# An attention block in 48 steps: when VectorE finishes g, and in which ticks y is transposed and split

**Profile.** How to read it: one execution, slowest core, us unless ns; L and a number is a source line. 1 busy time by engine, 2 the same in 40 slices (tenths; PEclk the granted TensorE clock), 3 DMA queues, 4 the chain that set the end, 5 groups by cost and what they waited for, 6 DMA issues and landing times.

```text
span 1413.5 us, 23612 instructions
## 1 busy us (share of the span) xinstructions
PE 1304.2 (92%) x7632; PEld 1234.9 (87%) x7632; DVE 1034.2 (73%) x2266; ACT 893.7 (63%) x2024; POOL 800.4 (57%) x616
## 2 busy tenths in 40 slices
PE   8789998999989999899999999999998999999996
PEld 7689988999888998899988999888998899888986
DVE  6766787767876688677877778777777866877772
ACT  4466666666666576666666667576666666676664
POOL 2266573665646666466664666456574665734444
PEclk9899999999999999999999999999999999999998
DMA  5555546555365544764457445565556555555443
GB/s 152 145 132 148 142 137 171 152 160 153 106 196 155 170 116 122 199 181 124 133 138 210 135 135 152 146 177 148 144 147 176 148 154 142 148 165 140 121 117 96
DMA packets 140825, 209.84 MB, mean 148 GB/s; under 512 B 29088, under 2 KB 85408, under 8 KB 140704
## 3 DMA queue, kind: packets, MB, share of 16 engines
q1 hardware_dynamic: 108512, 160.78, 41.7%
q10 hardware_dynamic: 32192, 47.54, 11.1%
HBM read 57.21 MB, written 37.75 MB: 67 GB/s over the span
## 4 chain that ended last, share of the span: by engine, by line
PE 37%; DVE 21%; SPq 16%; POOL 14%; issue 5%; DMA 4%; ACT 4%; ACTq 0%; POOLq 0%; DVEq 0%
SPq L277 15%; DVE quads L787 9%; DVE prob L758 7%; POOL pt_lo L402 7%; PE ps_s L423 6%; PE ps_s L425 6%; PE ps_s L424 6%; PE ps_y L423 4%; PE ps_y L425 4%; PE ps_y L424 4%; PE ps_s L431 3%; POOL phi_lo L384 3%; DMA prob<-quads 2%; POOL x_hi L360 2%; PE ps_t L545 2%
## 5 line engine op out<-in xcount | busy, mean ns | idle before, releaser
L402 POOL TENSOR_TENSOR pt_lo<-prob,pt_hi 128x512 fp32r<-128x512 f32 x432 | 555.3, 1291 | 509.3 <-ACT pt_hi L698 508.4
L758 DVE TENSOR_SCALAR_CACHE_REDUCE prob<-ps_s 128x768 f32<-128x768 f32 x432 | 406.2, 945 | 192.7 <-PE ps_s L425 118.2
L698 ACT ACTIVATE pt_hi<-prob 128x512 fp32r<-128x512 f32 x432 | 272.5, 631 | 241.4 <-DMA prob<-quads 122.1
L622 ACT ACTIVATE prob<-prob,neg_max 128x768 f32<-128x768 f32 x432 | 404.8, 937 | 9.5 <-DVE neg_max L764 7.8
L423 PE MATMUL ps_y<-pt_hi,g 128*128 128x384 f32 x864 | 333.3, 386 | 52.8 <-POOL pt_lo L402 30.6
L423 PE MATMUL ps_s<-phi_hi,th_hi 128*128 128x384 f32 x864 | 301.8, 349 | 23.3 <-DVE g_stage L738 13.0
L694 ACT ACTIVATE pt_hi<-ps_t 128x256 fp32r<-128x256 f32 x432 | 165.5, 383 | 214.8 <-PE ps_t L545 203.2
L425 PE MATMUL ps_y<-pt_hi,g 128*128 128x384 f32 x864 | 296.5, 343 | 0.0
L424 PE MATMUL ps_y<-pt_lo,g 128*128 128x384 f32 x864 | 295.7, 342 | 0.0
L425 PE MATMUL ps_s<-phi_hi,th_lo 128*128 128x384 f32 x864 | 293.2, 339 | 0.0
L424 PE MATMUL ps_s<-phi_lo,th_hi 128*128 128x384 f32 x864 | 292.3, 338 | 0.0
(11 more groups left out here) (90 smaller groups left out, 1321.1 us busy)
## 6 DMA issues: line engine op xcount, KB each, us to landing
prob<-quads SPq DMA_DIRECT2D x1152, 72.0 KB, 2.1
prob<-quads ACTq DMA_DIRECT2D x384, 72.0 KB, 2.2
xc<-x SPq DMA_DIRECT2D x48, 384.0 KB, 5.0
g_rows<-g_stage SPq DMA_DIRECT2D x48, 384.0 KB, 3.9
g<-g_rows SPq DMA_DIRECT2D x48, 384.0 KB, 5.5
res<-x SPq DMA_DIRECT2D x48, 384.0 KB, 3.8
out<-res ACTq DMA_DIRECT2D x47, 384.0 KB, 4.4
out<-res ACTq DMA_DIRECT2D x2, 192.0 KB, 1.8
```

Source lines behind the costliest of these rows:

```text
L402: nc.gpsimd.tensor_tensor(ring_moved(pt_lo, k), moved_pair(s, k), ring_moved(pt_hi, k).bitcast(F32), ALU.subtract).then_inc(lo0_ready, 1)
L622: nc.scalar.activation(prob[:, s % 2, q, cols], prob[:, s % 2, q, cols], ACT.Exp, bias=neg_max[:, s % 2, q:q + 1], accum_out=part_sum[:, s ...
L698: nc.scalar.activation(ring_moved(pt_hi, k), moved_pair(s, k), ACT.Copy).then_inc(hi0_ready, 1)
L758: nc.vector.tensor_scalar(prob[:, s % 2, q, part * 2 * UNIT:(part + 1) * 2 * UNIT].rearrange("p (u c) -> p u c", u=2), ps_s[:, at:at + 2, ...
```

**Starting point.**

| what | value |
|---|---|
| median of three runs | 1411.87 us (1408.96 to 1414.72) |
| the profiled execution: its time, its span | 1415.28 us, 1413.5 us |
| PE busy, share of the span | 1304.2 us, 92% |
| DVE busy | 1034.2 us, 73% |
| ACT busy | 893.7 us, 63% |
| POOL busy | 800.4 us, 57% |
| chain that ended last: PE, DVE, SPq, POOL | 37%, 21%, 16%, 14% |
| of it SPq L277 (SyncE issuing squares) | 15% |
| granted clock of TensorE | 0.99 |

**Task.**

```python
x_theta = conv1x1(x, w1, b1)                  # 128 channels
x_phi = conv1x1(x, w2, b2)
x_g = conv1x1(x, w3, b3)
x_g = x_g.reshape(B, -1, C_MID)               # (8, 2304, 128)
x_theta = x_theta.reshape(B, -1, C_MID)
x_phi = x_phi.reshape(B, C_MID, -1)           # (8, 128, 2304)
att = jnp.einsum('bnc,bcm->bnm', x_theta, x_phi)
att = jax.nn.softmax(att, axis=-1)            # 2304 x 2304
y = jnp.einsum('bnm,bmc->bnc', att, x_g)
y = y.reshape(B, C_MID, H, W)
return x + conv1x1(y, w4, b4)
```

**Modification.** In tick 0 VectorE completes g ahead of the wait for GpSimd (`lo0_ready`) and of the first copy of scores, instead of behind both. The transposes of y move from tick 5 to tick 8 (TensorE), its rounding from tick 6 to 9 (ScalarE), its rest from tick 7 to 10 (VectorE). ScalarE's eight squares were issued one a tick in ticks 10 to 17, with a wait ahead of the first until VectorE has transposed all spans; now two are issued in tick 11, with that wait, and one a tick in ticks 12 to 17.

```diff
-    T_SUM, T_YT, T_TURN, T_HI, T_LO, T_OUT, T_STORE = 2, LAG, LAG + 1, LAG + 2, LAG + 3, (T_PROJ, T_PROJ + 3), 1
+    T_SUM, T_YT, T_TURN, T_HI, T_LO, T_OUT, T_STORE = 2, LAG, 8, 9, 10, (T_PROJ, T_PROJ + 3), 1
...
-    MOVE_AT = {max(TURN_AT) + 1 + r * QUADS // 2 + i: (r, QUADS // 2 + i) for r in range(QUADS) for i in range(QUADS // 2)}
+    MOVE_AT = {max(TURN_AT) + 2: [(0, 2), (0, 3)]} | {max(TURN_AT) + 3 + i: [divmod(i + 2, 2)] for i in range(6)}
+    MOVE_AT = {t: [(r, QUADS // 2 + b % 2) for r, b in MOVE_AT[t]] for t in MOVE_AT}
...
-                if (r, b) == MOVE_AT[min(MOVE_AT)]:
+                if (r, b) == MOVE_AT[min(MOVE_AT)][0]:
                     act.wait_ge(span_turned, MOVED * PARTS * (steps_before + 1))
...
                     if t in MOVE_AT and has_next(s, last):
-                        move_square(g_step + 1, (s + 1) % STEPS, *MOVE_AT[t])
+                        for r, b in MOVE_AT[t]:
+                            move_square(g_step + 1, (s + 1) % STEPS, r, b)
...
                 for t in range(BLOCKS):
+                    if t == 0:
+                        for c, at in proj_chunks(s - 1, last):
+                            if at + 3 == BLOCKS:
+                                rest_of_g(n + 1, c)
                     if has_next(s, last):
                         if t == 0 and not first:
                             dve.wait_ge(lo0_ready, PAIRS * g_step)
                         for d in DUBS_AT.get(t, ()):
                             scores(STEP_DUBS * (g_step + 1), (s + 1) % STEPS, d)
-                        if t == 0:
-                            for c, at in proj_chunks(s - 1, last):
-                                if at + 3 == BLOCKS:
-                                    rest_of_g(n + 1, c)
```

More of the change, by code:

```diff
@@ L91, in nonlocal_block @@
     X_AT = (3, 5)
-    MOVE_AT = {max(TURN_AT) + 1 + r * QUADS // 2 + i: (r, QUADS // 2 + i) for r in range(QUADS) for i in range(QUADS // 2)}
+    MOVE_AT = {max(TURN_AT) + 2: [(0, 2), (0, 3)]} | {max(TURN_AT) + 3 + i: [divmod(i + 2, 2)] for i in range(6)}
+    MOVE_AT = {t: [(r, QUADS // 2 + b % 2) for r, b in MOVE_AT[t]] for t in MOVE_AT}
+    assert sum(MOVE_AT.values(), []) == [(r, QUADS // 2 + b) for r in range(QUADS) for b in range(2)] and max(MOVE_AT) < BLOCKS
     FIRST_PROJ = [(c, part) for c in range(STEPS)
@@ L680, in _ @@
                     exponentials(0, 0, q, part)
-            for r, b in MOVE_AT.values():
+            for r, b in sum(MOVE_AT.values(), []):
                 move_square(0, 0, r, b)
```

**Predicted.** It took SyncE's queue of 24 squares to set the pace in steps without projections, and TensorE, with VectorE and GpSimd in turn, in the others. Sum: 1411.9 - 15 - 5 = 1392 us, 8 times in 10 between 1379 and 1406.

**Effect.** New time over old: 0.9832, so faster.

The changed kernel takes 1387.97 us (median of 4 runs, 1387.23 to 1391.25), the kernel before beside it 1412.70 us (4 runs, 1408.96 to 1414.72). The ratio is 0.9832, 95% interval 0.9806 to 0.9859: 24.7 us less. The profiled executions have spans of 1385.4 us and 1413.5 us, at granted clocks of 0.993 and 0.990.

A forecast was written before the change was run, and what follows sets the result against it.

The forecast's parts named there:

- TensorE's 14 waits for the rest of g: Tick 0 after a step with two chunks: nearly all the waiting comes back, 13 to 17 us.
- VectorE had stood idle for 2.66 us ahead of its copy of scores: Tick 0 after two chunks: the rest of g, 0.54 us, fits into this idle time almost free.
- The second term: y's rest, 0.75 us, leaves VectorE's run of transposes in 6 to 10 steps: 5 to 7 us, summed as 5.
- where VectorE has slack: Tick 10, where y's rest is put: VectorE was said to have room there for its 0.75 us.
- the ones without projections: Steps paced by SyncE's queue of 24 squares; filling ScalarE's wait of 2.5 us a step is worth little there.
- nothing would shorten the queue of squares: SyncE's 24 squares, 15% of the chain: the change neither shortens that queue nor lets it start earlier.
- The way to the other side: Later ScalarE delays y's rest and third row block's exponentials, 0.5 us in 47 steps: 1420 us; slower by over 0.5%: 0.05.

**Why the prediction held in its result, and what it had wrong on the way.**

**The main cause of the gain is the order of VectorE's work in tick 0.** The prediction said that TensorE's 14 waits for the rest of g, 13.0 us in the matmuls and 17.5 us in the weight loads, would nearly all come back, 13 to 17 us. With VectorE's rest of g put first and nothing else changed the kernel took 1397.5 us against 1412.3, 14.8 us less, and by the medians only the 14 steps that end with such a tick 0 got shorter, each by 1.2 us (31.52 to 30.34 us), 16.6 us in the trace. The waits went to zero. The reason was right too: VectorE had stood idle for 2.66 us ahead of its copy of scores, and the 0.6 us for g fit in there, so that the copy was hardly held up, while score unit 2 no longer waited for copy and g one after the other.

**The second term had nearly the right size, and a reason that holds in other steps than those named.** The prediction counted 5 us (5 to 7 us in its terms) for y, on the ground that VectorE's 0.75 us leave the run of transposes that carries the chain in 6 to 10 steps. With y late and ScalarE's squares from tick 11, and g as before, the kernel took 1405.3 us, 7.0 us less. The row from which the term came (845.74 us, y's rest, 0.75 us) lies in step 3, and there nothing was gained: with only VectorE's rest of y late, and the transposes and the rounding left early, step 3 took 26.67 us against 26.52 us, and steps 1, 2 and 4 kept their lengths. Over steps 1 to 4 the whole move of y changes the medians by +0.3, -0.25, +0.15 and 0 us, which is no gain. Nor does tick 10 lie off the chain, as the prediction had it ("where VectorE has slack"). The chain of waits of the changed kernel, step 1, end of VectorE's run of transposes:

```profile
766.50 0.88 DVE quads L790
767.38 0.76 DVE y_lo L775 x3
768.18 0.44 PE ps_o L425
```

The rest of y is still on it, and TensorE now waits there for the convolution, 15.5 us in the matmuls over 38 steps.

**What y's move gives lies in steps 5 and 0**, the ones without projections, from which the prediction expected little: together they fell from 51.91 to 50.78 us, and seven times that is 7.9 us. Two things make it up. First, VectorE's 0.75 us do leave a run of transposes that is on the chain. In step 0, before:

```profile
927.79 0.88 DVE quads L787
928.68 0.75 DVE y_lo L772 x3
929.43 0.89 DVE quads L787
```

The last transpose of that step ended 13.9 us behind the last landing of the squares before, and 13.1 us behind it after. Take the time at which the last square has landed, for which ScalarE waits in tick 1 of step 0, and VectorE's reciprocal, which runs once a step in tick 2. From that landing to the reciprocal of step 1 it took 26.05 to 26.07 us, as medians at full clock, in all four kernels with VectorE's rest of y early, and 25.44 to 25.48 us in all four with it late. That is 0.6 us for each of seven images, 4.2 us, and the kernel with that rest alone late shows it too, in the one stretch in which the clock stayed up (25.48 us). Second, the last of the squares landed 0.5 us sooner by the medians, and in the changed kernel at nearly the same time in every image. This needs y and the squares together: the median landing came 25.85 us behind the reciprocal of step 5 before, 25.84 with y late alone, 25.72 with the squares from tick 11 alone, 25.28 with both and 25.35 with the whole change.

**Why VectorE's part moved alone was a loss.** With g first, the squares from tick 11 and only the rest of y late the kernel took 1404.8 us, against 1394.4 us with all of y early and 1388.0 us with all of it late. It has the gain of 0.6 us, but SyncE's squares were issued more slowly and landed later (26.31 us by the median), TensorE stood idle for longer behind them, and in six of the seven stretches of steps 5 and 0 its granted clock then fell from 2.4 to 1.2 GHz for 3.4 us, which cost 1.5 us each time. So the loss does not show that VectorE's work was beside the point. That the late landing brings on the fall is read from the traces: in all eight of them together the clock fell in 13 of these 56 stretches, in each after TensorE had been idle for 2.0 to 3.3 us at this place, and the others had idle times of at most 2.3 us. No run changed one without the other, and why the issue was slower is open.

**A wait of GpSimd that y's move removed gained nothing that the step lengths show.** ScalarE's three roundings of y, 0.88 us, no longer stand in tick 6 ahead of the exponentials and of the rounding of tick 7, which GpSimd waits for. With them in tick 6 GpSimd stood idle in tick 7 of step 1 for 0.3 to 0.9 us in most images (in the fifth 0.65 us in the kernel before, 0.88 us with g first, the squares from tick 11 and all of y early); with them in tick 9 it does not wait there. The page "PSUM — Partial Sum Buffer" of the Trainium skill, in its section on engine and sequencer instructions, says that the queues of ScalarE, VectorE and GpSimd are strictly first in, first out. The trace agrees: the rounding that GpSimd waits for began only when ScalarE was through with those of y and the exponentials behind them. But step 1 is not shorter with y late: 31.84 us against 31.52 us before.

**That nothing would shorten the queue of squares** was right of its issue and wrong of its end. In step 5 of the fifth image SyncE's 24 squares and the two loads of g among them took 16.07 us before, from the first issue to the last (899.70 to 915.77 us), and 16.01 us after (878.76 to 894.77 us). What fell is the time from there to the last landing. The chain before:

```profile
915.14 0.59 SPq L277
...
915.77 2.74 DMA prob<-quads
```

and after:

```profile
894.14 0.59 SPq L279
...
894.77 2.06 DMA prob<-quads
```

In the fourth and sixth image it was 2.39 and 2.76 us before and 2.07 us both times after. What differs ahead of it is on record: before, ScalarE's last two squares were issued behind the start of SyncE's two loads of g, and after, ahead of them. Before:

```profile
909.84 1.11 SPq L298 DMA_DIRECT2D g<-g_rows  x2
910.29 0.56 ACTq L648 DMA_DIRECT2D prob<-quads  x1
910.92 0.58 ACTq L648 DMA_DIRECT2D prob<-quads  x1
```

and after:

```profile
888.24 1.16 ACTq L650 DMA_DIRECT2D prob<-quads  x2
889.16 1.11 SPq L300 DMA_DIRECT2D g<-g_rows  x2
```

From issue to landing these two squares took 4.0 us before and 2.3 us after, and the eight squares of SyncE behind the loads 3.5 and 3.0 us, all by the median. The order is not all of it: with only y's rest late ScalarE's squares were ahead of the loads too, and the last square still took 2.06 to 3.0 us. Why the last square lands sooner stays open.

**The way to the other side did not come.** The prediction priced a delay of VectorE's rest of y, and through it of the last exponentials, by 0.5 us a step, 24 us in all. ScalarE's wait for VectorE's row maximum is there after the change, 21.4 us over 48 times against 7.8 us over 3 before, so some 0.3 us in each of 45 new cases. But in all kernels with VectorE's rest of y late step 3 grew by only 0.15 us and step 4 kept its length, and the kernel is faster.

**What to carry to other kernels.**

When an engine waits at the head of a stage and a small operation that another engine needs stands behind that wait, put it in front: read the idle time ahead of the first instruction, check that the inputs of the small one are there by then, and multiply the reader's wait by the number of stages; here 15 us were expected of it and 14.8 measured. When a part moved alone loses time, do not yet conclude that its work did not matter: look at the granted clock and at what landed when. Here the rest of y moved alone cost 10 us, and its gain of 0.6 us an image stood beside a larger loss from late squares and from a clock that fell in six of seven images. Add up rows of one stage kind at a time, by an instruction that runs once a stage, since differences of 0.2 us are then plain that the kernel's total hides.

**What the runs showed of the hardware.**

Issue times on SyncE's queue are not constant. One square usually takes 0.59 us to issue; in each profile some take longer, up to 2.1 us in the kernel before and 2.3 us with the rest of y late alone, and a single one of 1.71 us set back a step 5 of that kernel. What else ran in that stretch of 896.13 to 897.84 us, in that kernel:

```profile
896.06 2.53 POOL L404 TENSOR_TENSOR pt_lo<-prob,pt_hi 128x512 fp32r<-128x512 f32 x2 [1.33 <-ACT pt_hi L700]
...
896.42 0.97 DVE L790 STREAM_TRANSPOSE quads<-prob 128x768 f32<-128x768 f32 x1
...
897.43 1.33 ACTq L650 DMA_DIRECT2D prob<-quads  x2
```

ScalarE's first two squares begin inside it, yet no run set the queues apart, so the cause is open.

A late landing can cost more than its own delay. Steps 5 and 0 together took from 51.5 to 54.2 us from image to image before, and from 50.7 to 50.8 us in all seven of the changed kernel. All stretches of over 52.6 us, in all eight traces, are ones in which TensorE's granted clock fell from 2.4 to 1.2 GHz for 3.4 us or, once, 6.8 us, after an idle time of 2.0 to 3.3 us. At the lower clock a matmul of 128x384 took 0.52 us in place of 0.34, and a fall made the way from the last landing to step 1 longer by 1.5 us with only the rest of y late (26.96 against 25.48 us) and by 0.9 us in the kernel before (26.96 against 26.05 us). Part of the gain of the change is thus that the clock fell in none of its seven stretches. It takes both parts: with y late and the squares from tick 11 there was none either, and the two steps lay between 50.7 and 51.1 us; with y late alone there were three, between 50.8 and 54.3 us, and with the squares alone one, between 51.2 and 54.1.
